# Three groups of degree sums moved to TensorE, evictions put ahead of low stationary rows: a two-layer graph kernel on eight cores

## The chip, the cores and the metric

The kernel runs on one Trainium2 chip, as one program on all eight NeuronCores. Each core has TensorE (PE; its weight loads are PEld), VectorE (DVE), ScalarE (ACT), GpSimd (POOL) and SyncE (SP), all with queues of their own, and sixteen DMA engines. The metric is the time of one execution on the device, in microseconds, of the slowest core.

## The reference

The adjacency matrix `adj` has 4096 x 4096 elements and is sparse by value only; it is handled as a dense f32 matrix. `x` has 4096 x 256.

```python
# layer 0
deg  = jnp.sum(adj, axis=1)
dinv = (deg + 1.0) ** (-0.5)
aug  = dinv[:, None] * (adj + jnp.eye(n)) * dinv[None, :]
x    = layernorm(x + relu(aug @ x @ weight))
# layer 1
attn_a = sigmoid(concat([adj @ x, x]) @ Wa.T + ba)      # attn_b likewise with Wb
h      = x @ W_sa
scores = (h @ a_sa[0, :256])[:, None] + (h @ a_sa[0, 256:])[None, :]
e      = where(adj != 0, exp(-leaky_relu(scores, 0.01)), 0)
x_a    = e / (sum(e, axis=1) + 1e-5) @ h
x_b    = adj @ (x @ W_gcnb) + b_gcnb
out    = layernorm(x + sigmoid(attn_a * x_a + attn_b * x_b))
```

## The kernel before, in words

**Work per core.** Every core computes the whole of layer 0 for all 4096 nodes (it needs all of them as neighbours), and its own 512 rows of layer 1. The rows are rolled so that a core's own rows come first. The 4096 nodes are 32 tiles of 128 and 8 chunks of 512.

**Phases and units.** Layer 0 is `adj @ y` with `y = x @ weight` scaled by `dinv`. The scaled `y` of a tile is the stationary operand, and a block of `adj` (tile by chunk) is the moving one. A tile can only be used when its degree is known, so the tiles go in 11 phases (`PHASES`): phases 0 to 7 have two tiles each, phases 8 and 9 four, phase 10 eight. `plan()` writes out one list of units, numbered through; all engines walk this list. A unit of kind L takes two tiles (in phase 10 four) against one chunk. In phases 0 to 7 units 2 to 9, 10 to 18, 19 to 27 and so on form a phase; phase 8 begins with unit 73, phase 9 with 90, phase 10 with 108. Units of kind Y make a batch of `y`; A and E belong to layer 1 and stand in phase 10 only.

**f32 in three products.** Both operands are split in a high and a low part. ScalarE makes the high part of a unit's block (`high`, L1045), VectorE the low part (`low`, L713), and TensorE does 12 matmuls with 512 columns for a unit of two tiles: high x high, high x low, low x high, for two halves of the 256 features (L571). The stationary rows of a tile are made alike: ScalarE makes the high rows (`stationary_high`, L1054), VectorE the low rows (`stationary_low`, L759).

**Banks and evictions.** The L units take the PSUM banks `bank_l` and `bank_a` in turn (one pair for each, one bank for a half). A unit can start when VectorE has evicted the bank's last content, that of the unit two before (`keep`, L727, two halves; in phase 0 it is ScalarE, L1123). VectorE's loop over the units is, in this order: `low(u)`, the half sums below (phase 0), the low stationary rows of the next phase where they are due (`STA_LOW`: for two-tile phases and for phase 8 all in the last unit of the phase before), `keep_upto(u.n - 2)`, degrees where due. TensorE waits for all the stationary rows of a phase ahead of its first unit.

**Degrees.** A tile's degree is the sum of a row of `adj`. It comes from three sources: whole rows that ScalarE sums in pieces (L1030; these pieces are loaded through ScalarE's own DMA queue, L1013, four buffers), column sums of blocks that were loaded anyway, added up by POOL (`left_sum`, L1202), and for chunk 0 and some others by TensorE or VectorE. The degrees end in a narrow matmul (`left_degrees`, one column for a tile), a copy or add on VectorE, and a power on POOL (`roots`, L1211). For phases 0 and 1 it is chunk 0 that matters: its blocks for 18 tiles lie in nine groups (`START_GROUPS`), in two halves of 256 columns. VectorE adds the nine groups of each half into one sum (`half_sum`, L841, then two folds, L846 and L848), those of the second half spread over units 2 to 7 (`SECOND_SUMS_AT`), and `left_degrees(1)` behind unit 7 reads the folded sum (L600).

**Diagonals.** `adj + eye` is made by POOL (`diagonal`, L1189) on the block that holds the diagonal, one unit ahead of its use; ScalarE waits for it before the high part.

**Loads.** SP issues the blocks (`load_block`, L473) in the order of the units into six places; a place is free when the old block's low part is made and POOL has summed it. In the same queue are the transfers of `xt` (L451), which wait for the low part of a unit whose buffer they overwrite.

Of the kernel before, what the change touches and what calls it, by code (L numbers as in the profile page):

```python
# [30 lines left out]
P = 128  # L31
TILES = N // P
# [59 lines left out]
EARLY_Y = 2  # L92
# [29 lines left out]
SECOND_LOADS = [2, 0, 1, 3, 4, 5, 6, 7, 8]  # L122
SECOND_SUMS_AT = [0, 0, 0, 1, 1, 2, 3, 4, 5]


# [141 lines left out]
def two_layers(nc, x, xt, rows, blocks, first, own, w0, w_sa, w_sat, a_cols, w_gc, b_gc, w_sum, w_self, b_ab, eye, out):  # L267
    with ExitStack() as ctx:
# [249 lines left out]
        def _(pe):  # L518
# [19 lines left out]
            def unit(u):  # L538
# [4 lines left out]
                if u.n > START[0]:  # L543
                    pe.wait_ge(lo_ready, u.n + 1)
                for h in range(H):
                    if u is UNITS[-1] and h == 0:
# [47 lines left out]
            def left_degrees(k):  # L594

                a, b = PHASES[k]
                if k < 2:
                    pe.wait_ge(half_summed[k], 3)
                    for t in range(a, b):
                        ins = pe.matmul(bank_t[0][:, t - a:t - a + 1], start_sum[:, (t - a) * P:(t - a + 1) * P], ones[:, 0:1],  # L600
                                        start=True, stop=True)
                    ins.then_inc(left_done, 1)
                    return
# [5 lines left out]
                for t in range(a, b):  # L609
# [6 lines left out]
                    if by_pe:  # L616
# [3 lines left out]
                        for n, row in enumerate(parts):  # L620
                            ins = pe.matmul(bank_t[0][:, t - a:t - a + 1], row, eye_sb[:, 0:1],
                                            start=not by_pool and n == 0, stop=n == len(parts) - 1)
                ins.then_inc(left_done, 1)

            def y_batch(u):
# [44 lines left out]
            for k in range(LAST):  # L670
                if k:
                    pe.wait_ge(sta_ready, PHASES[k][1] // 2)
                units = UNITS[START[k]:START[k + 1]]
                for j, u in enumerate(units):
                    if u.kind == "Y":
                        y_batch(u)
                    else:
                        unit(u)
                    if k == SETUP and j == len(units) - 2:
                        score_setup()  # L680
                    if j == len(units) - LEFT_AT[k]:
                        left_degrees(k + 1)
            pe.wait_ge(sta_ready, TILES // 2)
            for q, u in enumerate(UNITS[START[LAST]:]):
# [25 lines left out]
        def _(dve):  # L710
# [28 lines left out]
            def degrees(k):  # L739
                a, b = PHASES[k]  # L740
                if k < 2:
                    dve.wait_ge(left_done, k + 1)
                    ins = dve.tensor_copy(degp1[:, a:b], bank_t[0][:, 0:b - a])
                else:
                    dve.wait_ge(row_done, ROWS_UPTO[k])
                    dve.tensor_reduce(degp1[:, a:b], deg_parts[:, a:b, :], AX_X, ALU.add)
                    dve.drain()
                    dve.wait_ge(left_done, k + 1)
                    ins = dve.tensor_tensor(degp1[:, a:b], degp1[:, a:b], bank_t[0][:, 0:b - a], ALU.add)  # L749
# [76 lines left out]
            def half_sum(h, g):  # L826
# [15 lines left out]
                if g <= 2:  # L842
                    ins.then_inc(half_summed[h], 1)
                if g == len(START_GROUPS) - 1:
                    dve.drain()
# [21 lines left out]
            for k in range(LAST):  # L867
                units = UNITS[START[k]:START[k + 1]]
                for u in units:
                    if u.n > START[0]:  # L870
                        low(u)
                    if k == 0:
                        for g in range(len(START_GROUPS)):
                            if SECOND_SUMS_AT[g] == u.n - START[0]:
                                half_sum(1, g)
                    for quarter, before in enumerate(STA_LOW[AHEADS[k]]):
                        if u.n == START[k + 1] - before:
                            stationary_low(k + 1, quarter)
                    keep_upto(u.n - 2)
                    if u.n == START[SETUP] + 6:  # L880
# [294 lines left out]
        def _(pool):  # L1175
# [63 lines left out]
            for k in range(LAST):  # L1239
                for u in UNITS[START[k]:START[k + 1]]:  # L1240
                    for soon in UNITS[u.n + 1:u.n + 2]:
                        if soon.diagonal and soon.k in range(2, LAST):
# [74 lines left out]
```

## Time and profile before

| | us |
|---|---|
| median of 3 runs | 567.65 (566.69 to 567.96) |
| the profiled execution | 567.99 |
| span of its slowest core (core 3) | 566.2 |
| spans of the other cores | 560.8 to 566.0 |

| engine of core 3 | busy us | share of the span |
|---|---|---|
| TensorE matmul | 508.9 | 90% |
| TensorE weight load | 420.2 | 74% |
| VectorE | 465.2 | 82% |
| ScalarE | 320.3 | 57% |
| GpSimd | 270.3 | 48% |

All times are counted from the first instruction of the core (the span's start). In a timeline a row is: start in us, length in us, engine, line of the kernel, operation, output <- inputs, shape, count, and in brackets the idle time of the engine ahead of it with what ended this idle time. A matmul's end is modelled and lies over the start of the next. The chain of waits is followed back from the last instruction; its rows are start, length, what.

### The profile page before, as it was taken

Reading aid. Unit: us, or ns where it says so; the run is one execution under the profiler, and the core shown is the slowest. Engines: PE = TensorE matmul, PEld = TensorE weight load, DVE = VectorE, ACT = ScalarE, POOL = GpSimd, SP = SyncE. Lnnn points to the kernel's source line nnn. Section 1 sums busy time; section 2 is a strip of 40 time slices with the busy share of each in tenths; the row PEclk is TensorE's granted clock in tenths of the full one; section 3 lists DMA queues with packets and bytes.
Section 4 is the critical chain, followed back from the end, with each engine's and each line's share of the span. In section 5 each row is a group of like instructions: output and inputs, shape, how many; then the busy total and the mean of one; then the engine's idle time right before and its main releaser. Section 6 shows DMA issues by size and latency. Waiting matters only on the chain.

```text
span 566.2 us, 6836 instructions; the slowest of 8 cores (560.8 to 566.2 us)
## 1 busy us (share of the span) xinstructions
PE 508.9 (90%) x2326; PEld 420.2 (74%) x2326; DVE 465.2 (82%) x646; ACT 320.3 (57%) x449; POOL 270.3 (48%) x205
## 2 busy tenths in 40 slices
PE   3079999799999999979999999999899999988894
PEld 3058777678888887858888888887688777866683
DVE  2798797698999999898688668489989999898835
ACT  2145875637692858645381575254868395856601
POOL 0182949598989989394071210045341634426001
PEclk9578999799999999979999999999999999999798
DMA  8999987997998799848658619984065383320000
GB/s 244 336 302 285 317 241 213 320 306 252 270 316 298 185 332 300 294 161 273 201 183 261 235 41 333 322 301 141 21 223 193 109 211 111 113 74 1 1 0 37
DMA packets 32674, 118.35 MB, mean 209 GB/s; under 512 B 4096, under 2 KB 5632, under 8 KB 29056
## 3 DMA queue, kind: packets, MB, share of 16 engines
q1 hardware_dynamic: 23424, 88.29, 46.9%
q10 hardware_dynamic: 9216, 29.63, 18.2%
q8 instruction: 18, 0.29, 0.2%
q14 instruction: 16, 0.13, 0.1%
HBM read 117.38 MB, written 0.52 MB: 208 GB/s over the span
## 4 chain that ended last, share of the span: by engine, by line
PE 49%; issue 15%; DVE 11%; POOL 8%; POOLq 6%; DMA 4%; ACT 3%; SPq 1%; DVEq 1%; ACTq 0%
PE bank_a L571 22%; PE bank_l L571 21%; POOL deg_left L1219 5%; DVE part_lo L713 4%; POOLq L1206 4%; PE bank_e L637 3%; DVE sta_lo L759 3%; DMA stay<-in_first 2%; DMA pieces<-in_rows 2%; DVE agg L727 2%; POOLq L1204 2%; SPq L478 1%; PE bank_e L571 1%; POOL deg_left L1202 1%; ACT pieces L1090 1%
## 5 line engine op out<-in xcount | busy, mean ns | idle before, releaser
L713 DVE TENSOR_TENSOR part_lo<-raw,part_hi 128x1024 fp32r<-128x1024 f32 (+1 forms) x109 | 172.2, 1585 | 20.3 <-ACT part_hi L1045 19.8
L1045 ACT ACTIVATE part_hi<-raw 128x1024 fp32r<-128x1024 f32 (+1 forms) x109 | 134.0, 1244 | 83.5 <-POOL raw L1189 20.1
L1202 POOL TENSOR_TENSOR deg_left<-deg_left,raw 128x512 f32<-128x512 f32 (+1 forms) x92 | 158.7, 1725 | 14.7 <-issue 6.0
L571 PE MATMUL bank_l<-part_hi,sta_hi 128*128 128x512 f32 x288 | 116.9, 406 | 13.1 <-DVE part_lo L713 9.3
L571 PE MATMUL bank_a<-part_hi,sta_hi 128*128 128x512 f32 x272 | 108.8, 400 | 11.6 <-DVE agg L727 6.3
L571 PE MATMUL bank_l<-part_hi,sta_lo 128*128 128x512 f32 x288 | 114.7, 399 | 0.0
L571 PE MATMUL bank_l<-part_lo,sta_hi 128*128 128x512 f32 x288 | 114.7, 399 | 0.0
L571 PE MATMUL bank_a<-part_hi,sta_lo 128*128 128x512 f32 x272 | 107.0, 393 | 0.0
L571 PE MATMUL bank_a<-part_lo,sta_hi 128*128 128x512 f32 x272 | 107.0, 393 | 0.0
L1219 POOL TENSOR_TENSOR deg_left<-deg_left,nodes 128x256 f32<-128x256 f32 x32 | 35.9, 1150 | 102.2 <-ACT deg_left L1072 102.2
L571 PEld LDWEIGHTS bank_l<-part_hi,sta_hi 128*128 128x128 f32 x288 | 55.7, 194 | 26.5 <-DVE part_lo L713 10.7
L571 PEld LDWEIGHTS bank_a<-part_hi,sta_hi 128*128 128x128 f32 x272 | 51.9, 191 | 26.1 <-issue 14.7
L1030 ACT ACTIVATE pieces<-pieces 128x1024 f32<-128x1024 f32 (+3 forms) x64 | 60.8, 950 | 9.5 <-DMA pieces<-in_rows 7.8
L571 PEld LDWEIGHTS bank_l<-part_hi,sta_lo 128*128 128x128 f32 x288 | 55.6, 193 | 12.2
L571 PEld LDWEIGHTS bank_l<-part_lo,sta_hi 128*128 128x128 f32 x288 | 55.8, 194 | 11.2
L727 DVE TENSOR_TENSOR agg<-bank_l,agg 128x512 f32<-128x512 f32 x84 | 54.5, 682 | 10.1 <-PE bank_l L571 9.1
L571 PEld LDWEIGHTS bank_a<-part_hi,sta_lo 128*128 128x128 f32 x272 | 51.8, 190 | 11.2
L571 PEld LDWEIGHTS bank_a<-part_lo,sta_hi 128*128 128x128 f32 x272 | 51.9, 191 | 10.5
L727 DVE TENSOR_TENSOR agg<-bank_a,agg 128x512 f32<-128x512 f32 x74 | 48.2, 681 | 9.2 <-PE bank_a L571 9.2
L1211 POOL TENSOR_TENSOR dinv<-degp,half 128x2 f32<-128x2 f32 (+2 forms) x11 | 14.7, 1336 | 85.4 <-DVE degp L749 65.3
L571 PE MATMUL bank_e<-part_hi,sta_hi 128*128 128x512 f32 x80 | 33.0, 412 | 4.4 <-DVE part_lo L713 4.4
L1189 POOL TENSOR_TENSOR raw<-raw,eye_sb 128x128 f32<-128x128 f32 x30 | 22.9, 784 | 28.2 <-DMA raw<-in_blocks 14.7
(128 smaller groups left out, 674.9 us busy)
## 6 DMA issues: line engine op xcount, KB each, us to landing
raw<-in_blocks SPq DMA_DIRECT2D x84, 512.0 KB, 6.9
pieces<-in_rows ACTq DMA_DIRECT2D x50, 512.0 KB, 7.1
raw<-in_blocks SPq DMA_DIRECT2D x16, 1024.0 KB, 7.6
raw<-in_own SPq DMA_DIRECT2D x8, 1024.0 KB, 4.9
nodes<-in_xt SPq DMA_DIRECT2D x6, 512.0 KB, 7.8
nodes<-in_first SPq DMA_DIRECT2D x6, 512.0 KB, 12.7
pieces<-in_first SPq DMA_DIRECT2D x4, 512.0 KB, 11.4
stay<-in_first SPq DMA_DIRECT2D x4, 512.0 KB, 14.5
```

The lines of the kernel that those rows point to most:

```text
L571: ins = pe.matmul(banks[h][:], sta[:, s, h * P:(h + 1) * P], mov[:, cols], start=first and n == 0, stop=last and n == len(order) - 1)
L637: ins = pe.matmul(banks_of(u)[j // 2][:, (j % 2) * D:(j % 2 + 1) * D], sta[:, at], mov[:, h, :], start=h == 0 and m == 0, stop=h == H - 1 ...
L713: dve.tensor_tensor(made(part_lo, u), source(u), made(part_hi, u).bitcast(F32), ALU.subtract).then_inc(lo_ready, 1)
L727: dve.tensor_tensor(agg[:, u.i, h, :], banks[h][:], agg[:, u.i, h, :], ALU.add).then_inc(kept[h], 1)
L759: ins = dve.scalar_tensor_tensor(out=sta_lo[:, slot_of(t), :], in0=nodes[:, t, :], scalar=dinv[:, t:t + 1], in1=sta_hi[:, slot_of(t), :].b ...
L1030: act.activation(piece, piece, ACT.Copy, accum_out=deg_parts[:, st, w:w + 1]).then_inc(row_done, 1)
L1045: act.activation(made(part_hi, u), source(u), ACT.Copy).then_inc(hi_ready, 1)
L1189: ins = pool.tensor_tensor(square, square, eye_sb[:], ALU.add)
L1202: ins = pool.tensor_tensor(to, p, q, ALU.add)
L1206: pool.drain()
L1211: pool.tensor_tensor(dinv[:, a:b], degp1[:, a:b], half[:, 0:b - a], ALU.pow).then_inc(dinv_ready, 1)
L1219: pool.tensor_tensor(val[:, r, :], val[:, r, :], nodes[:, RT * c + r, :], ALU.add).then_inc(added, 1)
```

## The change

- The second halves of groups 6, 7 and 8 of chunk 0 (`PE_GROUPS`) are no longer added by VectorE. TensorE sums them itself: `start_degrees` takes each 128 x 128 block as stationary operand against one column of ones, into `bank_t[0]` for the phase's first tile and `bank_e[0]` for the second. Group 6 stands behind unit 6, groups 7 and 8 behind unit 7 (`PE_SUMS_AT`). VectorE folds after group 5. `left_degrees(1)` adds the folded sum to the same two columns, and two copies take them out.
- In VectorE's loop `keep_upto(u.n - 2)` stands ahead of `stationary_low`.
- TensorE's wait for the stationary rows stands in the unit, behind the wait for the low part, in units of chunk 0, and asks for the rows of this unit's own tiles.
- POOL adds a diagonal two units ahead.

```diff
@@ -121,6 +121,8 @@
 SECOND_SUMS_AT = [0, 0, 0, 1, 1, 2, 3, 4, 5]
+PE_GROUPS = (6, 7, 8)
+PE_SUMS_AT = (4, 5, 5)
@@ -542,6 +544,8 @@ (tensor, unit)
                 if u.n > START[0]:
                     pe.wait_ge(lo_ready, u.n + 1)
+                    if u.kind == "L" and u.i == 0:
+                        pe.wait_ge(sta_ready, u.tiles[1] // 2)
@@ -597,8 +601,8 @@ (tensor, left_degrees)
                     for t in range(a, b):
-                        ins = pe.matmul(bank_t[0][:, t - a:t - a + 1], start_sum[:, (t - a) * P:(t - a + 1) * P], ones[:, 0:1],
-                                        start=True, stop=True)
+                        to = bank_t[0][:, t - a:t - a + 1] if k == 0 else (bank_t[0], bank_e[0])[t - a][:, 0:1]
+                        ins = pe.matmul(to, start_sum[:, (t - a) * P:(t - a + 1) * P], ones[:, 0:1], start=k == 0, stop=True)
@@ -622,6 +626,19 @@ (tensor)
+            def start_degrees(g):
+                pairs = START_GROUPS[g]
+                pe.wait_ge(half_in[1][g], 16)
+                if g == PE_GROUPS[0]:
+                    pe.wait_ge(y_kept, EARLY_Y)
+                    pe.wait_ge(deg_ready, 1)
+                at = pairs_at(pairs, 1)
+                for q in range(2 * len(pairs)):
+                    for r, bank in enumerate((bank_t[0], bank_e[0])):
+                        block = at[:, q // 2, (q % 2) * HALF + r * P:(q % 2) * HALF + (r + 1) * P]
+                        pe.matmul(bank[:, 0:1], block, ones[:, 0:1], start=g == PE_GROUPS[0] and q == 0, stop=False)
@@ -668,8 +685,6 @@ (tensor, phases)
-                if k:
-                    pe.wait_ge(sta_ready, PHASES[k][1] // 2)
@@ -678,9 +693,12 @@
+                    if k == 0:
+                        for g, at in zip(PE_GROUPS, PE_SUMS_AT):
+                            if at == j:
+                                start_degrees(g)
                     if j == len(units) - LEFT_AT[k]:
                         left_degrees(k + 1)
-            pe.wait_ge(sta_ready, TILES // 2)
@@ -740,7 +758,11 @@ (vector, degrees)
-                    ins = dve.tensor_copy(degp1[:, a:b], bank_t[0][:, 0:b - a])
+                    if k == 0:
+                        ins = dve.tensor_copy(degp1[:, a:b], bank_t[0][:, 0:b - a])
+                    else:
+                        dve.tensor_copy(degp1[:, a:a + 1], bank_t[0][:, 0:1])
+                        ins = dve.tensor_copy(degp1[:, a + 1:b], bank_e[0][:, 0:1])
@@ -841,7 +863,7 @@ (vector, half_sum)
-                if g == len(START_GROUPS) - 1:
+                if g == (PE_GROUPS[0] if h else len(START_GROUPS)) - 1:
@@ -871,12 +893,12 @@ (vector, units)
-                            if SECOND_SUMS_AT[g] == u.n - START[0]:
+                            if SECOND_SUMS_AT[g] == u.n - START[0] and g not in PE_GROUPS:
                                 half_sum(1, g)
+                    keep_upto(u.n - 2)
                     for quarter, before in enumerate(STA_LOW[AHEADS[k]]):
                         if u.n == START[k + 1] - before:
                             stationary_low(k + 1, quarter)
-                    keep_upto(u.n - 2)
@@ -1238,7 +1260,7 @@ (gpsimd, units)
-                    for soon in UNITS[u.n + 1:u.n + 2]:
+                    for soon in UNITS[u.n + 2:u.n + 3]:
                         if soon.diagonal and soon.k in range(2, LAST):
                             diagonal(soon)
```

## Rows read from the trace of the kernel before

**Rows 1.** View of the cores: span and mean granted clock of two of eight.
```profile
core 0: 562.0 us, clock 0.962
core 3: 566.2 us, clock 0.957
```

**Rows 2.** The page's chain of waits, shares by engine, core 3.
```profile
PE 49%; issue 15%; DVE 11%; POOL 8%; POOLq 6%; DMA 4%; ACT 3%; SPq 1%; DVEq 1%; ACTq 0%
```

**Rows 3.** Timeline of TensorE, core 3: instructions behind idle time.
```profile
85.59 0.47 PE L571 MATMUL bank_a<-part_hi,sta_hi 128*128 128x512 f32 x1 [1.45 <-DVE agg L727]
...
105.56 0.79 PE L571 MATMUL bank_l<-part_hi,sta_hi 128*128 128x512 f32 x1 [3.07 <-DVE part_lo L713]
...
245.54 0.77 PE L571 MATMUL bank_a<-part_hi,sta_hi 128*128 128x512 f32 x1 [3.40 <-DVE agg L727]
...
406.40 0.50 PE L571 MATMUL bank_l<-part_hi,sta_hi 128*128 128x512 f32 x1 [2.22 <-DVE part_lo L713]
```

**Rows 4.** Timeline of VectorE, core 3, at the change from phase 1 to 2.
```profile
81.89 2.95 DVE L759 SCALAR_TENSOR_TENSOR sta_lo<-nodes,dinv,sta_hi 128x256 fp32r<-128x256 f32 x2
84.77 1.28 DVE L727 TENSOR_TENSOR agg<-bank_a,agg 128x512 f32<-128x512 f32 x2
85.97 1.21 DVE L713 TENSOR_TENSOR part_lo<-nodes,part_hi 128x1024 fp32r<-128x1024 f32 x1
```

**Rows 5.** Chain of waits in order of time, core 3: start, length, what.
```profile
105.56 5.50 PE bank_l L571 x12
...
120.26 2.72 PE bank_l L571 x12
...
239.07 5.73 DVE sta_lo L759 x4
...
245.54 5.46 PE bank_a L571 x12
...
406.40 5.78 PE bank_l L571 x24
```

**Rows 6.** Timeline of VectorE, core 3: second-half adds of groups 7 and 8.
```profile
46.14 2.14 DVE L841 TENSOR_TENSOR agg<-agg,stay 128x1024 f32<-128x1024 f32 x1
...
49.92 1.23 DVE L841 TENSOR_TENSOR agg<-agg,stay 128x1024 f32<-128x1024 f32 x1 [0.51 <-issue]
```

**Rows 7.** Timeline of TensorE, core 3: left_degrees(1) and the next unit's start.
```profile
53.95 0.50 PE L600 MATMUL bank_t<-ones_r,agg 128*128 128x1 f32 x4
54.31 0.49 PE L571 MATMUL bank_l<-part_hi,sta_hi 128*128 128x512 f32 x1
```

**Rows 8.** Chain of waits, core 3: left_degrees(10), eight one-column matmuls.
```profile
333.22 1.68 PE bank_t L614 x16
```

**Rows 9.** Timelines of VectorE, POOL and TensorE, core 3, ahead of unit 10.
```profile
59.12 1.29 POOL L1202 TENSOR_TENSOR deg_left<-deg_left,raw 128x512 f32<-128x512 f32 x1 [0.16 <-issue]
59.17 2.33 DVE L713 TENSOR_TENSOR part_lo<-stay,part_hi 128x1024 fp32r<-128x1024 f32 x1
61.60 0.47 PE L571 MATMUL bank_l<-part_hi,sta_hi 128*128 128x512 f32 x1 [0.64 <-issue]
```

**Rows 10.** Timeline of VectorE, core 3: first low row of phase 9.
```profile
285.32 1.13 DVE L759 SCALAR_TENSOR_TENSOR sta_lo<-nodes,dinv,sta_hi 128x256 fp32r<-128x256 f32 x1 [0.72 <-ACT sta_hi L1054]
```

**Rows 11.** Timelines of POOL, SP's queue and ScalarE, core 3, near unit 20.
```profile
86.14 1.79 POOL L1189 TENSOR_TENSOR raw<-raw,eye_sb 128x128 f32<-128x128 f32 x2 [0.16 <-issue]
87.20 0.33 SPq L451 DMA_DIRECT2D nodes<-in_xt  x1
88.00 1.06 ACT L1045 ACTIVATE part_hi<-raw 128x1024 fp32r<-128x1024 f32 x1 [3.88 <-issue]
```

**Rows 12.** Chain of waits, core 3: the piece of rows ahead of unit 24.
```profile
90.13 11.99 DMA pieces<-in_rows
```

**Rows 13.** Timeline of TensorE, core 0: behind idle time.
```profile
101.69 0.50 PE L571 MATMUL bank_l<-part_hi,sta_hi 128*128 128x512 f32 x1 [1.19 <-DVE part_lo L713]
...
241.66 0.76 PE L571 MATMUL bank_a<-part_hi,sta_hi 128*128 128x512 f32 x1 [4.13 <-DVE agg L727]
```

## Prediction

> **What bounds the kernel now.** I read five views. First the cores: they lie between 560.8 and 566.2 us, and the profiled core 3 is the slowest [rows 1]. The profiled execution took 567.99 us, 1.8 beyond that span; the median of the runs shown, 567.65, is 0.34 lower. Second the page's chain of waits: TensorE holds half of it, VectorE 11% [rows 2]. Third the timeline of TensorE, searched for idle time: from 40 to 404 us it has few holes, so each hole there is worth its length. Four end with an eviction (VectorE, L727): 1.45 us ahead of unit 18 and 3.40 ahead of unit 72 [rows 3], and two more of the same kind, 0.69 ahead of unit 27 (at 117.26) and 0.59 ahead of unit 45 (at 168.51). All stand at the end of a phase. One of 3.07 ends at 105.56 with a low part. Fourth the timeline of VectorE at those places: the eviction that TensorE waits for is queued behind the low stationary rows of the next phase (L759), two at 1.47 us each [rows 4], or, into phase 8, four in 5.73 [rows 5]. Fifth the chain in time: behind the holes of 3.07 and 3.40 a unit took 5.50 and 5.46 us for the usual 2.72, the lower of the two clock levels (1.2 for 2.4 GHz), while behind the 2.22 that end at 406.40 a unit of 24 matmuls took 5.78, only 0.34 above twice 2.72 [rows 5]. So the hole into phase 8 costs 3.40 + 2.74 = 6.1 us, the one at 105 costs 3.07 + 2.78 = 5.9.
>
> **TensorE's own sums (start).** Three adds leave VectorE, 1.2 to 2.1 us each [rows 6]. They bring nothing by going: the last of them began at 49.92 and two short folds follow, while TensorE came to the matmul that reads the folded sum only at 53.95, straight from unit 7 [rows 7]. In their place come 3 groups x 8 = 24 matmuls with one column. An f32 matmul stands as two records (two matmuls of L600 are x4). Four records took 54.31 - 53.95 = 0.36 us, 0.09 each; sixteen of the same shape took 1.68, 0.105 each [rows 8]. A group is sixteen records, so I take 48 x 0.105 = 5.0 us, with 4.3 as the lower bound. TensorE runs without a hole there, so they lie on its path: behind unit 6 and unit 7, ahead of left_degrees(1). That they wait for data is excluded: VectorE's add of the last group began at 49.92, so its load had landed, and TensorE comes to it some 5 us later. The second copy of the degrees costs about 0.1. What follows the degrees in turn (degree copy, POOL's root, ScalarE's high and VectorE's low rows, the low part of unit 10) moves with them; TensorE waited 0.64 for that low part [rows 9], and part of this wait is used up. Units 10 to 17 come 4.4 us later (3.6 to 5.0). VectorE, ScalarE and both DMA queues hang on those units and move along.
>
> The Trainium skill ("TensorE: Matmul & The Clock Gate", section "Back-to-back issue gap") gives about 60 cycles for a matmul of 1 to 64 columns. By that the 48 records would cost about 1.2 us (an estimate from that page), which would be rival 3 below; the records here are some four times dearer, and the sum goes by them.
>
> **Evictions ahead of the low rows.** In the last unit of a phase VectorE now does low part, eviction of the unit two before, low rows; then the first low part of the next phase. Behind the eviction, which waits for TensorE, are now queued the low rows and that low part, and TensorE needs both for the next phase's first unit. Count from the end of the unit two before the last: second half of the eviction 0.69 at most (half of 1.28, plus start), two low rows 2.95, low part 1.21, together 4.85 us; TensorE works on the last two units for 2 x 2.72 = 5.44 meanwhile [rows 4, 5]. That is covered, by 0.6. So the holes of 0.69 and 0.59 go. Into phase 2 VectorE is late for another reason: the low part of unit 19 ends where it did (87.10) plus 4.4, 91.5, while TensorE is ready at 84.14 + 4.4 + 2.83 = 91.4; it starts unit 19 at about 91.6, for 88.42 before: 3.2 later, so 1.2 of the 1.45 are won.
>
> Into phase 8 there are four low rows: 0.69 + 5.73 + 1.21 = 7.6 behind the end of unit 70 (245.54 - 3.40 - 2.72 = 239.4), so unit 73 starts at 247.05; TensorE is through with unit 72 at 244.86. A hole of 2.2 stays, by the row of 406.40 without the low clock but with 0.34 on the next unit. Before, unit 73 started at 251.0. Won: 3.6 us (1.1 if the clock falls after all).
>
> Into phase 9 a first low row of 1.13 now comes behind an eviction's wait [rows 10]. If the cover is the 0.6 found above, 0.5 of it shows; if VectorE is ahead, none. I take 0.2.
>
> **Diagonal two units ahead.** ScalarE stood 3.88 us ahead of unit 20, whose diagonal POOL reached only after the left sum of unit 18, at 86.14 to 87.93 [rows 11]. Now POOL does it before that sum. Behind a wait for its load the left sums of units 18 and later are queued; the load is issued some six blocks early, so I cost that at nothing (if it were late, POOL's sums, and so the loads that reuse the buffers, would move by the delay). ScalarE's rows then come at about 88.6, only 0.6 later than now although all else is 3 to 4 later.
>
> **The waits in the unit.** TensorE waits for stationary rows behind its low part's wait, and for two tiles instead of four. VectorE makes the low part after the rows, so the row wait is over by then: nothing.
>
> **The hole at 102.5.** It is a transfer: the piece of rows issued at 90.13 took 11.99 us, while SP, once it had issued the node transfer at 87.20, sent raw blocks from 87.6 on [rows 11, 12]. Now the piece goes out at about 90.8 and the raw blocks only behind unit 19's low part, from 91.9 on: it has less ahead of it. Landing at 102.5 or before is enough, since ScalarE (1.06), the high part (1.04) and the low part (1.23) then end by 105.8, and TensorE comes at 102.49 + 3.2 = 105.7. No wait, no low clock: unit 24 is done at about 108.5, for 110.85 before. So the 3.2 late turn into 2.3 early.
>
> **The sum, core 3:** +3.2, -5.5 (102.5), -0.69 - 0.59, -3.6, +0.2 = -7.0 us: span 559.2. Core 0 has no such stall (a hole of 1.19 at 101.69, 4.13 into phase 8 [rows 13]): +4.4 - 1.0 - 1.2 - 1.2 (a unit partly at the lower clock there) - 1.1 - 3.9 + 0.2 = -3.8, 558.2. So the slow kind of core still sets the time: 559.2 + 1.8 = 561.0 for an execution like the profiled one, 560.7 for the median. Between the two kinds of core the 4.2 us that arise by 105 are still there at the end (562.0 and 566.2), so what is won early is kept. For this case 558 to 563.5 (sums 4.3 to 5.0, the clock into phase 8).
>
> **Rivals.**
> 1. The transfer moves along: the piece shares its way with the same raw blocks and lands 3 us later too. Then the hole and the low clock at 105 stay, and the sum is +3.2 - 1.3 - 3.6 + 0.2 = -1.5: 566.2 us, at the edge of no change. For it: DMA is busy through the whole stretch, and ScalarE's queue and SP's run side by side. Against: the piece now leaves ahead of the raw blocks.
> The Trainium skill ("DMA: Bandwidth & Descriptors", section "Issuing engines are not separate DMA queues") says that transfers of all engines run on the same sixteen and interleave; by that the order of issue alone would protect the piece little. The 11.99 for a piece issued behind others agrees, no row shows the other order.
> 2. Slower: the eviction only hands the wait on. Place: VectorE's queue between the eviction and the next phase's first low part. A low part takes 1.21 as a rule, but 2.33 where POOL works beside it [rows 9]. Then 0.69 + 2.95 + 2.33 = 5.97 against 5.44: 0.5 at each of seven changes of phase, 3.5 in place of 2.7, and into phase 8 3.3 and the low clock, as now. The late low parts also hold the loads back, so that nothing is won at 102.5, and the 5.0 of TensorE's sums stay: 5.0 + 0.8 = +5.8, 573 us. It decides from a low part of 5.44 - 0.69 - 2.95 = 1.8 us on. Against: the rows right behind the low rows are 1.21 in the phases looked at.
> The Trainium skill ("GPSIMD Engine Reference", section "1. Specifications") has GpSimd share its SBUF interfaces with VectorE's instructions of two SBUF inputs, which low rows and low parts are; the 2.33 beside a POOL add agrees.
> 3. TensorE's sums cost next to nothing on the path (records cheaper than those of the degree matmuls, or a wait there that core 3 does not show). Then 102.5 is reached early, the piece goes out 2.9 earlier by the diagonal, and unit 24 ends about 5.4 earlier: -5.4 - 1.3 - 3.6 + 0.2 = -10: 557.5 us. Against: TensorE has no hole from 40 to 60.
>
> **How the numbers follow.** My forecast 0.62, rival 1 0.14, rival 2 0.12, rival 3 0.08, else 0.04. The range reaches to rivals 1 and 3: 557 to 567. About 0.2% is what a measurement here can tell from no change, 566.5 to 568.8. Faster: 0.62 + 0.08 + over half of rival 1 = 0.78; same: the rest of rival 1 and a part of the unknown, 0.09; slower: rival 2 and a little, 0.13.
>
> **What would show it.** Right: x16 groups of narrow matmuls of about 1.7 us between units 6, 7 and 8; unit 10 at about 66; no idle time <- L727 at the ends of phases 1, 2 and 4; into phase 8 a hole of about 2 that ends with a low part; unit 24 without a wait at full clock. Wrong: a hole of 3 at 105 still (rival 1); holes <- L713 at every change of phase (rival 2); unit 10 near 62 (rival 3).

## The result and the profile after

The changed kernel took 574.02 us (median, 573.18 to 576.17); the kernel before, run on the same chip, 567.17 (565.78 to 567.96). The ratio is 1.0123, with a 95% interval of 1.0106 to 1.0140: about 7 us slower, where 7 us faster was forecast. The profiled execution, from which the rows below are, took 576.17 us, 8.2 more than the profiled one before.

The page after, of its slowest core (7): the span, busy time by engine, and the shares of the chain of waits [rows 2]. In line numbers, the unit's matmuls moved from L571 to L575, the low part from L713 to L731, the eviction from L727 to L745, the low rows from L759 to L781; L640 are TensorE's new sums and L605 is `left_degrees`.

```profile
span 574.4 us, 6931 instructions; the slowest of 8 cores (564.8 to 574.4 us)
...
PE 519.0 (90%) x2374; PEld 429.4 (75%) x2374; DVE 458.0 (80%) x644; ACT 319.9 (56%) x449; POOL 270.3 (47%) x205
...
PE 43%; issue 16%; DVE 15%; DMA 7%; POOL 7%; POOLq 6%; ACT 3%; DVEq 1%; SPq 0%; ACTq 0%
```

The view of the cores after [rows 1]: they spread over 9.6 us, where it was 5.4 before. Core 0 ends 2.8 us later than before and core 3 7.2; core 5 (566.0 before) ends 0.8 earlier. Core 3 is no longer the last.

```profile
core 0: 564.8 us, clock 0.960
...
core 3: 573.4 us, clock 0.964
...
core 5: 565.2 us, clock 0.963
...
core 7: 574.4 us, clock 0.957
```

**The start.** Timeline of TensorE, core 3, after [rows 7, 8]:

```profile
51.03 0.28 PE L640 MATMUL bank_t<-ones_r,nodes 128*128 128x1 f32 x2
...
52.73 0.49 PE L575 MATMUL bank_a<-part_hi,sta_hi 128*128 128x512 f32 x1
...
55.59 0.28 PE L640 MATMUL bank_t<-ones_r,stay 128*128 128x1 f32 x2
...
59.08 0.36 PE L605 MATMUL bank_t<-ones_r,agg 128*128 128x1 f32 x2
...
59.53 0.49 PE L575 MATMUL bank_l<-part_hi,sta_hi 128*128 128x512 f32 x1
...
60.84 0.63 PE L575 MATMUL bank_l<-part_hi,sta_lo 128*128 128x512 f32 x1
...
63.40 0.63 PE L575 MATMUL bank_l<-part_hi,sta_lo 128*128 128x512 f32 x1
```

Group 6 took 52.73 - 51.03 = 1.70 us, groups 7 and 8 took 3.49: 5.19 together. Then seven matmuls of unit 8 follow each other by 0.43 us instead of 0.23. The trace shows no hole of TensorE there, and still it ran at the lower level. Table by stretch of core 3, after (columns: stretch, its length, busy time of PE, PEld, DVE, ACT, POOL, granted clock, DMA share, GB/s):

```profile
55.50:59.00 3.50, 3.50 (x34) 3.46 (x32) 0.00 (x0) 0.60 (x1) 0.00 (x0) 1.00 0.94 341
59.00:62.00 3.00, 3.00 (x14) 2.52 (x15) 1.36 (x3) 0.34 (x1) 1.99 (x2) 0.78 0.08 30
62.00:65.00 3.00, 3.00 (x10) 2.35 (x10) 2.40 (x3) 2.94 (x6) 2.70 (x3) 0.65 0.53 175
```

and the same stretches before:

```profile
55.50:59.00 3.50, 3.50 (x17) 2.85 (x17) 2.96 (x3) 3.50 (x8) 3.33 (x2) 1.00 0.97 319
59.00:62.00 3.00, 2.36 (x11) 1.69 (x10) 2.50 (x2) 2.59 (x5) 2.73 (x2) 1.00 1.03 330
62.00:65.00 3.00, 3.00 (x15) 2.45 (x14) 1.34 (x1) 3.00 (x6) 2.73 (x2) 1.00 0.94 317
```

The new sums go at the pace of their weight loads: 32 of them, one for each record, keep PEld busy for 3.46 of the 3.50 us. VectorE and POOL stand still from 55.5 to 59 and ScalarE nearly so, and the transfers that they would set free are missing in the next stretch (DMA share 0.08 for 1.03). Timelines of VectorE, POOL and ScalarE, core 3, after:

```profile
59.70 0.16 DVE L764 COPY degp<-bank_t 128x1 f32<-128x1 f32 x1 [8.40 <-PE bank_e L605]
...
60.01 1.62 POOL L1233 TENSOR_TENSOR dinv<-degp,half 128x2 f32<-128x2 f32 x1 [12.54 <-DVE degp L765]
...
61.66 0.91 ACT L1076 ACTIVATE sta_hi<-nodes,dinv 128x256 fp32r<-128x256 f32 x2 [5.28 <-POOL dinv L1233]
```

**At 105** the hole of core 3 [rows 3] is gone, at full clock: unit 24 starts at 107.48 without a wait.

**Into phase 5**, timelines of VectorE, POOL and TensorE, core 3, after:

```profile
168.76 0.69 DVE L745 TENSOR_TENSOR agg<-bank_a,agg 128x512 f32<-128x512 f32 x1 [0.29 <-PE bank_a L575]
169.37 2.83 DVE L781 SCALAR_TENSOR_TENSOR sta_lo<-nodes,dinv,sta_hi 128x256 fp32r<-128x256 f32 x2
172.12 2.33 DVE L731 TENSOR_TENSOR part_lo<-nodes,part_hi 128x1024 fp32r<-128x1024 f32 x1
174.37 1.28 DVE L745 TENSOR_TENSOR agg<-bank_l,agg 128x512 f32<-128x512 f32 x2
175.57 1.21 DVE L731 TENSOR_TENSOR part_lo<-raw,part_hi 128x1024 fp32r<-128x1024 f32 x1
...
172.07 3.51 POOL L1224 TENSOR_TENSOR deg_left<-deg_left,raw 128x512 f32<-128x512 f32 x2 [0.16 <-issue]
175.74 2.20 POOL L1224 TENSOR_TENSOR deg_left<-deg_left,raw 128x512 f32<-128x512 f32 x1 [0.16 <-issue]
...
175.20 0.47 PE L575 MATMUL bank_l<-part_hi,sta_hi 128*128 128x512 f32 x1 [1.04 <-DVE agg L745]
```

The hole ahead of the phase's last unit has gone and one ahead of the next phase's first unit has come. It ends with the next eviction, that of the last-but-one unit, which now stands behind eviction, low rows and low part. The low part takes 2.33, where it took 1.21 in its old place [rows 4]. This is no chance of one row. Before, with an eviction between the low rows and the low part, it took 1.21 on all eight cores into phases 2, 3 and 5 to 8 (1.7 into 4). After, directly behind the low rows, it takes 2.3 on all eight into phases 3 and 5 to 8 (1.5 into 2 and 4). The rows show what decides: POOL's add begins at 172.07, the low part at 172.12, and the low part takes 2.33; the next low part begins at 175.57, ahead of POOL's add at 175.74, and takes 1.21, while that add takes 2.20. Into phases 6 and 7 the holes are 0.82 and 0.87, into phase 3 it is 2.26.

**Into phase 8**, timelines of VectorE and TensorE, core 3, after [rows 5]:

```profile
245.62 0.69 DVE L745 TENSOR_TENSOR agg<-bank_a,agg 128x512 f32<-128x512 f32 x1 [0.16 <-PE bank_a L575]
246.22 5.83 DVE L781 SCALAR_TENSOR_TENSOR sta_lo<-nodes,dinv,sta_hi 128x256 fp32r<-128x256 f32 x4
251.98 2.30 DVE L731 TENSOR_TENSOR part_lo<-stay,part_hi 128x1024 fp32r<-128x1024 f32 x1
254.21 1.28 DVE L745 TENSOR_TENSOR agg<-bank_l,agg 128x512 f32<-128x512 f32 x2
...
255.03 0.56 PE L575 MATMUL bank_l<-part_hi,sta_hi 128*128 128x512 f32 x1 [4.01 <-DVE agg L745]
255.38 0.63 PE L575 MATMUL bank_l<-part_lo,sta_hi 128*128 128x512 f32 x1
```

The hole stays (4.01 for 3.40), and the lower clock behind it too: units 73 and 74 take 262.16 - 255.03 = 7.13 us for the usual 5.44.

### The profile page after: what moved, and what is told of

It is laid out like the page before. It is cut to its first block, busy times and chain, and to the rows that moved or that the text cites. A ratio compares the mean times of both kernels' runs of the same rounds, so it can differ in the third digit from the quotient of the medians.

```text
span 574.4 us, 6931 instructions; the slowest of 8 cores (564.8 to 574.4 us)
## 1 busy us (share of the span) xinstructions
PE 519.0 (90%) x2374; PEld 429.4 (75%) x2374; DVE 458.0 (80%) x644; ACT 319.9 (56%) x449; POOL 270.3 (47%) x205
## 4 chain that ended last, share of the span: by engine, by line
PE 43%; issue 16%; DVE 15%; DMA 7%; POOL 7%; POOLq 6%; ACT 3%; DVEq 1%; SPq 0%; ACTq 0%
PE bank_l L575 19%; PE bank_a L575 17%; DVE part_lo L731 7%; DMA raw<-in_blocks 4%; POOL deg_left L1241 4%; POOLq L1228 4%; DVE agg L745 3%; PE bank_e L654 3%; DVE sta_lo L781 2%; DMA pieces<-in_rows 2%; PE bank_e L575 2%; DMA raw<-in_first 2%; POOLq L1226 1%; DVE agg L863 1%; ACT part_hi L1067 1%
## 5 line engine op out<-in xcount | busy, mean ns | idle before, releaser
L731 DVE TENSOR_TENSOR part_lo<-raw,part_hi 128x1024 fp32r<-128x1024 f32 (+1 forms) x109 | 171.6, 1581 | 25.8 <-ACT part_hi L1067 25.0
L1224 POOL TENSOR_TENSOR deg_left<-deg_left,raw 128x512 f32<-128x512 f32 (+1 forms) x92 | 160.7, 1746 | 16.7 <-issue 5.9
L575 PE MATMUL bank_l<-part_hi,sta_hi 128*128 128x512 f32 x288 | 117.9, 410 | 17.5 <-DVE agg L745 8.0
L575 PE MATMUL bank_l<-part_lo,sta_hi 128*128 128x512 f32 x288 | 115.8, 403 | 0.0
L575 PE MATMUL bank_l<-part_hi,sta_lo 128*128 128x512 f32 x288 | 115.4, 401 | 0.0
L575 PE MATMUL bank_a<-part_hi,sta_hi 128*128 128x512 f32 x272 | 108.4, 398 | 6.6 <-DVE part_lo L731 6.5
L575 PE MATMUL bank_a<-part_lo,sta_hi 128*128 128x512 f32 x272 | 107.4, 395 | 0.0
L575 PE MATMUL bank_a<-part_hi,sta_lo 128*128 128x512 f32 x272 | 107.4, 395 | 0.0
L1241 POOL TENSOR_TENSOR deg_left<-deg_left,nodes 128x256 f32<-128x256 f32 x32 | 33.5, 1075 | 109.9 <-ACT deg_left L1094 109.9
L575 PEld LDWEIGHTS bank_l<-part_hi,sta_hi 128*128 128x128 f32 x288 | 56.1, 195 | 33.1 <-DVE part_lo L731 18.4
L575 PEld LDWEIGHTS bank_a<-part_hi,sta_hi 128*128 128x128 f32 x272 | 52.1, 191 | 19.5 <-issue 5.2
L575 PEld LDWEIGHTS bank_l<-part_hi,sta_lo 128*128 128x128 f32 x288 | 56.3, 196 | 12.4
L575 PEld LDWEIGHTS bank_l<-part_lo,sta_hi 128*128 128x128 f32 x288 | 56.2, 195 | 11.2
L575 PEld LDWEIGHTS bank_a<-part_hi,sta_lo 128*128 128x128 f32 x272 | 51.9, 191 | 11.1
L745 DVE TENSOR_TENSOR agg<-bank_l,agg 128x512 f32<-128x512 f32 x84 | 54.5, 682 | 6.9 <-PE bank_l L575 5.6
L575 PEld LDWEIGHTS bank_a<-part_lo,sta_hi 128*128 128x128 f32 x272 | 51.9, 191 | 10.7
L745 DVE TENSOR_TENSOR agg<-bank_a,agg 128x512 f32<-128x512 f32 x74 | 48.4, 682 | 10.5 <-PE bank_a L575 10.5
L731 DVE TENSOR_TENSOR part_lo<-nodes,part_hi 128x1024 fp32r<-128x1024 f32 (+1 forms) x18 | 25.0, 1391 | 13.9 <-ACT part_hi L1067 13.9
```

The lines of the kernel that those rows point to most:

```text
L575: ins = pe.matmul(banks[h][:], sta[:, s, h * P:(h + 1) * P], mov[:, cols], start=first and n == 0, stop=last and n == len(order) - 1)
L731: dve.tensor_tensor(made(part_lo, u), source(u), made(part_hi, u).bitcast(F32), ALU.subtract).then_inc(lo_ready, 1)
L745: dve.tensor_tensor(agg[:, u.i, h, :], banks[h][:], agg[:, u.i, h, :], ALU.add).then_inc(kept[h], 1)
L1224: ins = pool.tensor_tensor(to, p, q, ALU.add)
L1241: pool.tensor_tensor(val[:, r, :], val[:, r, :], nodes[:, RT * c + r, :], ALU.add).then_inc(added, 1)
```

## The experiments

Each row of this table is one profiled execution. For each of the eight cores I took from TensorE's timeline where a unit starts, counted from the start of unit 2; the row is the median over the cores, less the same of the kernel before, in us. The stretches between the columns are what is compared, and those around units 19 to 28 with care: e5, e6 and e12, whose code is alike up to there, stand at -0.8, -2.2 and -4.3 at unit 26 and at -0.7, -1.5 and -3.2 at unit 28.

| kernel | unit 8 | 9 | 10 | 19 | 26 | 28 | 64 | 75 | 108 |
|---|---|---|---|---|---|---|---|---|---|
| changed kernel | +5.7 | +7.4 | +6.9 | +5.3 | +3.5 | +5.3 | +7.6 | +7.9 | +7.9 |
| e1 sums back | -0.1 | -0.1 | -0.1 | -1.6 | -2.2 | -2.4 | -0.1 | +0.6 | +0.6 |
| e2 order back | +5.7 | +7.5 | +7.0 | +6.4 | +3.2 | +6.9 | +6.1 | +6.0 | +5.9 |
| e3 both back | 0.0 | 0.0 | 0.0 | -0.8 | -3.4 | +1.3 | +0.3 | 0.0 | 0.0 |
| e4 diagonal back | +5.7 | +7.2 | +6.6 | +6.3 | +7.4 | +7.6 | +8.4 | +9.2 | +9.1 |
| e8 sums alone | +5.9 | +7.9 | +7.3 | +7.3 | +6.8 | +6.8 | +6.8 | +7.8 | +7.8 |
| e7 low part first | +5.6 | +7.3 | +6.9 | +4.9 | +3.2 | +4.0 | +6.1 | +6.4 | +6.3 |
| e9 sums spread | +4.7 | +5.5 | +5.3 | +4.2 | +1.3 | +2.5 | +5.4 | +5.8 | +5.8 |
| e11 POOL short | +5.6 | +7.6 | +7.2 | +5.2 | +3.0 | +2.2 | +1.5 | +1.8 | +1.8 |
| e5 early order | 0.0 | 0.0 | -0.1 | -1.3 | -0.8 | -0.7 | -1.1 | -1.0 | -1.0 |
| e6 split rows | -0.2 | -0.1 | -0.2 | -1.5 | -2.2 | -1.5 | -1.6 | -3.9 | -3.9 |
| e10 e6, diagonal one ahead | -0.4 | -0.3 | -0.4 | -0.3 | +0.5 | +0.7 | +0.3 | -2.7 | -2.7 |
| e12 e6, new order into 8 | -0.1 | -0.1 | -0.2 | -1.6 | -4.3 | -3.2 | -2.8 | -5.4 | -5.4 |

Times are compared by their ratio to the kernel before on the same chip; e9 to e11 ran on one where that took 569.85 us.

**The edits taken apart.** In e1 VectorE adds all nine groups:

```diff
-PE_GROUPS = (6, 7, 8)
-PE_SUMS_AT = (4, 5, 5)
+PE_GROUPS = ()
+PE_SUMS_AT = ()
...
-                if g == (PE_GROUPS[0] if h else len(START_GROUPS)) - 1:
+                if g == len(START_GROUPS) - 1:
```

> The changed kernel with VectorE adding all nine groups again; eviction order, diagonal two ahead and the waits stay changed. Theory: TensorE's sums cost 6 to 7 us at the start (5.2 of records on the path and a later degree chain), and the hole at 105 went by the diagonal two ahead, so it stays away: 574.0 - 6.5 = 567.5 us. Rival: that hole went because all units were late there (the piece of rows had more time to land); then it comes back with its low clock (5.5): about 573 us.

568.1 us, ratio 1.0015 (0.9995 to 1.0034): 6 us gone with the sums, the number of the theory. Its other half did not hold: a hole of 1.7 to 3.2 us stands ahead of unit 24 on five of the eight cores, on four of them with the lower clock behind it, where the changed kernel has no lower clock there on any.

In e2 the eviction goes behind the low rows again:

```diff
-                    keep_upto(u.n - 2)
                     for quarter, before in enumerate(STA_LOW[AHEADS[k]]):
                         if u.n == START[k + 1] - before:
                             stationary_low(k + 1, quarter)
+                    keep_upto(u.n - 2)
```

> The changed kernel with keep_upto behind the low rows again; TensorE's sums and all else stay changed. Theory: the new order costs some 6 us from phase 3 to phase 8 (core 3 goes from -0.4 to +5.8 against the kernel before): about 568 us, holes ahead of a phase's first unit <- the next eviction gone, holes of 0.6 and 3.4 ahead of a phase's last units back. Rival: the order is neutral and VectorE is late through the start alone: 573 to 574 us.

574.02 us, 1.0108 (1.0077 to 1.0139): the rival's number. But the order isn't idle; it gives and takes. From unit 28 to 75 the old order gains 0.9 here where the changed kernel loses 2.6; between units 26 and 28 it loses 3.7 where the changed kernel loses 1.8.

e3 makes both of these edits:

> Only the diagonal two ahead and the waits in the unit stay changed. Theory: both costs are gone and the gain at 105 stays: 574.0 - 6.5 - 6 = 561.5 us, faster than the kernel before. Rival: the diagonal alone does nothing: 567 us, as before.

567.82 us, 0.9995 (0.9976 to 1.0015): the rival. What the diagonal wins by unit 26 (3.4 us) is lost by unit 28. Timelines of ScalarE, VectorE and TensorE, core 1 of e3:

```profile
108.01 1.06 ACT L1063 ACTIVATE part_hi<-raw 128x1024 fp32r<-128x1024 f32 x1 [3.64 <-DMA raw<-in_blocks]
108.98 0.90 ACT L1072 ACTIVATE sta_hi<-nodes,dinv 128x256 fp32r<-128x256 f32 x2
...
110.99 2.90 DVE L777 SCALAR_TENSOR_TENSOR sta_lo<-nodes,dinv,sta_hi 128x256 fp32r<-128x256 f32 x2
113.81 1.28 DVE L745 TENSOR_TENSOR agg<-bank_a,agg 128x512 f32<-128x512 f32 x2
...
114.63 0.76 PE L575 MATMUL bank_a<-part_hi,sta_hi 128*128 128x512 f32 x1 [4.17 <-DVE agg L745]
```

The next block hasn't landed; behind it in ScalarE's queue wait the high rows of phase 3, behind these VectorE's low rows, behind these the eviction. Here the new order helps: e1, the same kernel but for the order, has nothing of this loss.

In e4 the diagonal is one unit ahead again:

```diff
-                    for soon in UNITS[u.n + 2:u.n + 3]:
+                    for soon in UNITS[u.n + 1:u.n + 2]:
```

> The changed kernel with the diagonal one unit ahead again. Theory: the hole at 105 with its low clock comes back: 574 + 5.5 = 579.5 us. Rival: the diagonal has no part in it, 574 us.

577.8 us, 1.0190 (1.0153 to 1.0228), 3.8 more than the changed kernel. Between units 19 and 26 this kernel loses 1.1 where the changed one gains 1.8: the diagonal does shorten that stretch, by 3 here and not by 5.5. One pair is rough: over all profiles the stretch changes by -3.2 to +0.5 in the ten kernels with the diagonal two ahead (mean -1.8) and by -0.5 to +1.1 in the four with it one ahead (mean +0.4), so some 2 us. The lower clock stands in that stretch on 19 of 80 cores with two and on 15 of 32 with one: rarer, not gone.

e8 is the kernel before with TensorE's sums alone:

> The kernel before with TensorE's sums alone (eviction order, diagonal and waits as before). Theory: unit 10 comes 6.9 us later by the median over the cores, as with all four edits, and nothing gives it back: 567.5 + 7 = about 574.5 us, up to 577 if the late diagonal costs more here. Rival: TensorE is late at a place where the kernel before waits anyway (the hole at 105), which swallows up to 3 us of it: 571 us.

575.64 us, 1.0133 (1.0114 to 1.0152). The +7.3 of unit 10 are still there, as +6.8, at unit 64. No later wait swallows them; the sums alone are the slowdown, and the other three edits together change the time by nothing clear (e1).

**Why unit 9 comes 7.4 late for 5.2 of records.** Unit 8 starts 5.7 late, and unit 9 another 1.7. I first took this for a wait: VectorE makes the low part of unit 9 behind the copy of the degrees. In e7 it makes it ahead:

```diff
                     if u.n > START[0]:
                         low(u)
+                    if u.n == START[1] - 1:
+                        degrees(1)
...
-                    if u.n == START[k + 1] - AHEADS[k]:
+                    if k and u.n == START[k + 1] - AHEADS[k]:
                         degrees(k + 1)
```

> The changed kernel, in which VectorE makes the low part of unit 9 ahead of the copy of the degrees and not behind it. Theory: the hole of 1.4 ahead of unit 9 is that place in VectorE's queue; unit 9 starts straight behind the sums, unit 10 then waits for its own low part, 0.7 to 1.4 us earlier than now: 572.9 us. Rival: only the degrees set unit 10 and nothing is won: 574.0 us.

575.42 us, 1.0130 (1.0108 to 1.0152), unit 9 at +7.3, unit 10 at +6.9: that theory fell. Timelines of VectorE and TensorE, core 3 of e7: the low part is there at 54.9, and unit 8 is slow all the same.

```profile
53.66 1.23 DVE L731 TENSOR_TENSOR part_lo<-raw,part_hi 128x1024 fp32r<-128x1024 f32 x1 [2.04 <-ACT part_hi L1069]
...
61.38 0.63 PE L575 MATMUL bank_l<-part_hi,sta_hi 128*128 128x512 f32 x1
```

e9 spreads the groups, so that fewer narrow matmuls stand in a row:

```diff
-PE_SUMS_AT = (4, 5, 5)
+PE_SUMS_AT = (3, 4, 5)
```

> The changed kernel with TensorE's three groups spread: one each behind units 5, 6 and 7 instead of one behind 6 and two behind 7. Theory: the granted clock fell to 0.5 behind 4 us of one-column matmuls in a row (59 to 64 us, TensorE without a hole), which made unit 8 1.7 us longer; with 1.7 us of them at a time the clock stays and unit 9 comes 5.2 to 5.7 us later than in the kernel before instead of 7.4: 572.4 us. Rival: the sums cost what they cost in records and the clock falls anyway: 574.0 us.

575.29 us, 1.0098 (1.0071 to 1.0125): the time can't tell it from the changed kernel. The traces can. Matmuls of 128x512 that took 0.60 to 0.66 us between 48 and 72 us, by core: none on all eight before and in e1; 6 to 11 on all eight in the changed kernel (8, 6, 8, 7, 6, 8, 11, 6); 6, 7 and 7 on three cores and none on five in e9. Within e9 the price stands by itself: unit 8 takes 4.4 us on the three cores and 2.9 on the five, 1.5 us for some 7 matmuls at 0.20 more each. It doesn't all last: from unit 9 to unit 10 the five take 4.5 us, with a wait of 0.74 for the low part of unit 10, and the three 3.6 to 3.7 without one, so some 0.6 of the 1.5 are left at unit 10. That e9 is 1.0 ahead of the changed kernel at unit 8 already is not the clock's doing, and I did not trace it.

**Why the new order costs after phase 3.** In e11 POOL's sums around the changes of phase take two columns, and the rest of these degree sums is left out:

```diff
+                if any(START[k] - 4 <= u.n <= START[k] + 1 for k in range(3, 9)):
+                    to, tile = to[:, 0:2], [b[:, 0:2] for b in tile]
```

> The changed kernel, in which POOL's left sums of the last four and first two units around the changes into phases 3 to 8 take two columns only (the rest of these degree sums is left out). Theory: the low part behind the low rows takes 2.3 us beside POOL; without POOL it takes 1.2, and the holes of 0.8 to 1.0 ahead of phases 5, 6 and 7 go, those into 3 and 8 shrink by 1.1 each: 4 to 5 us less, 569.5 us. Rival: the low rows alone make VectorE late, POOL has no part in it: 574.0 us.

571.22 us, 1.0036 (1.0016 to 1.0056), 0.9% or 5 us under the changed kernel. From unit 28 to 64 it gains 0.6, where the changed kernel loses 2.3. Core 3 of e11 holds both cases. POOL had no work at the change into phase 5, and had fallen behind into its full sums at the change into phase 7. Timelines of VectorE, POOL and TensorE:

```profile
164.67 0.87 DVE L781 SCALAR_TENSOR_TENSOR sta_lo<-nodes,dinv,sta_hi 128x256 fp32r<-128x256 f32 x2
165.46 1.22 DVE L731 TENSOR_TENSOR part_lo<-nodes,part_hi 128x1024 fp32r<-128x1024 f32 x1
...
212.41 2.58 DVE L781 SCALAR_TENSOR_TENSOR sta_lo<-nodes,dinv,sta_hi 128x256 fp32r<-128x256 f32 x2
214.91 2.32 DVE L731 TENSOR_TENSOR part_lo<-nodes,part_hi 128x1024 fp32r<-128x1024 f32 x1
...
168.77 3.72 POOL L1226 TENSOR_TENSOR deg_left<-deg_left,raw 128x512 f32<-128x512 f32 x2 [7.41 <-DMA raw<-in_blocks]
...
211.97 2.74 POOL L1226 TENSOR_TENSOR deg_left<-deg_left,raw 128x512 f32<-128x512 f32 x2 [3.24 <-DMA raw<-in_blocks]
214.86 3.51 POOL L1226 TENSOR_TENSOR deg_left<-deg_left,raw 128x512 f32<-128x512 f32 x2 [0.16 <-issue]
...
166.58 0.39 PE L575 MATMUL bank_a<-part_hi,sta_hi 128*128 128x512 f32 x1
...
217.98 0.47 PE L575 MATMUL bank_l<-part_hi,sta_hi 128*128 128x512 f32 x1 [0.78 <-DVE agg L745]
```

Rows and low part take 2.1 us without POOL and no hole follows; beside POOL they take 4.8, and 0.78 of hole comes. The other cores say the same. Into phase 3 the low part takes 1.2 on all eight, and the hole ahead of unit 28, 1.5 to 2.3 us on all eight in the changed kernel, is gone on all eight (0.1 at most). Into phase 5 it takes 1.2 on two cores and neither has a hole; it takes 2.3 on the other six, with holes of 0.8 to 1.0 on four and 0.2 on two. Into phase 8 POOL works again and a hole of 3.83 stays. The shorter sums also set blocks free earlier, so not all of the 5 us need be VectorE's.

**Versions that keep what helps.** e5: sums back, diagonal two ahead, the new order in phases 1 and 2 alone (the edit is shown against e3).

```diff
+                    if k < 3:
+                        keep_upto(u.n - 2)
                     for quarter, before in enumerate(STA_LOW[AHEADS[k]]):
...
                     keep_upto(u.n - 2)
```

> VectorE sums all nine groups, diagonal two ahead; the eviction stands ahead of the low rows only in phases 1 and 2 (rows of phases 2 and 3), behind them from phase 3 on. Theory: the order wins where the low rows wait for late high rows (into phases 2 and 3) and costs where VectorE has no such wait (phases 5 to 8, +3 to +4 us by the medians over the cores), so this keeps the one without the other: 568 - 3.5 = about 564.5 us. Rival: the order does nothing anywhere that lasts, since transfers set the pace later: 568 us.

565.38 us, 0.9956 (0.9940 to 0.9972): faster than both. From unit 28 to 75 it loses nothing (-0.7 to -1.0) where e1 loses 3.0.

e6: in addition the last two low rows of phase 8 are made behind its first unit's low part. TensorE's wait in the unit, for two tiles only, is what allows this.

```diff
-                        if u.n == START[k + 1] - before:
+                        if u.n == START[k + 1] - before and (k != 7 or quarter < 2):
                             stationary_low(k + 1, quarter)
                     keep_upto(u.n - 2)
+                    if u.n == START[8]:
+                        stationary_low(8, 2)
+                        stationary_low(8, 3)
```

> As the kernel with the early evictions, and of the four low rows into phase 8 the last two are made behind the first unit's low part and the eviction there. Theory: the hole of 4.1 ahead of phase 8's last-but-one unit is VectorE's four low rows in one go (5.73); with two of them it is about 1, a hole of up to 2 stays ahead of the second unit of phase 8, and the lower clock behind the long hole goes: 2 to 4 us under that kernel, about 561.5 us. Rival: VectorE's work is only moved and the wait with it: the same as that kernel, 564.5 us.

562.33 us, 0.9894 (0.9875 to 0.9914): 6 us under the kernel before, the fastest seen along with e12. Timelines of VectorE and TensorE, core 3 of e6:

```profile
235.21 2.95 DVE L777 SCALAR_TENSOR_TENSOR sta_lo<-nodes,dinv,sta_hi 128x256 fp32r<-128x256 f32 x2
238.08 1.28 DVE L745 TENSOR_TENSOR agg<-bank_a,agg 128x512 f32<-128x512 f32 x2
...
241.61 1.91 DVE L777 SCALAR_TENSOR_TENSOR sta_lo<-nodes,dinv,sta_hi 128x256 fp32r<-128x256 f32 x2
243.44 2.32 DVE L731 TENSOR_TENSOR part_lo<-stay,part_hi 128x1024 fp32r<-128x1024 f32 x1
...
238.90 0.47 PE L575 MATMUL bank_a<-part_hi,sta_hi 128*128 128x512 f32 x1 [2.24 <-DVE agg L745]
245.82 0.50 PE L575 MATMUL bank_l<-part_hi,sta_hi 128*128 128x512 f32 x1 [1.21 <-DVE part_lo L731]
```

The two holes together (3.45) are about as long as the one of 3.40 [rows 3]. But units 64 to 75 gain 2.3 us by the medians: between 235 and 270 us every core before has 5 to 11 matmuls of 0.60 to 0.66 us, in e6 three cores have 7 and five none. In e10 and e12, which split the rows too, no core and one core have them. Behind two shorter holes the clock mostly stays at the upper level.

e10 is e6 with the diagonal one unit ahead (the edit of e4):

> The kernel with early evictions and split low rows (562.3 us), but the diagonal one unit ahead as before. Theory: the diagonal two ahead wins some 2 us at unit 24 by the medians, of which the late degrees of phase 3 take a part back: 563.5 to 564.5 us. Rival: all of it is taken back there, 562.3 us.

565.62 us, 0.9935 (0.9911 to 0.9960), 0.4% above e6, with intervals that just overlap; the diagonal is likely worth some 2 us once the order keeps them.

e12 is e6 with the new order into phase 8 too (`if k < 3 or k == 7`):

> The kernel with early evictions and split low rows, and the eviction ahead of the low rows in phase 7 too (where two low rows are left). Theory: the hole of 1.3 to 2.2 ahead of phase 7's last unit goes, one of about 1.0 ahead of phase 8's first comes, as into phases 5 to 7 of the changed kernel: 0.5 to 1 us less, ratio to before 0.9885 instead of 0.9894. Rival: the wait is moved by a unit and costs the same or more, 0.9894 or above.

562.09 us, 0.9894 (0.9867 to 0.9920): the rival. The wait is moved by a unit and costs the same.

## Why the prediction was wrong, step by step

The sum for core 3 against the medians over the cores of the profiled execution, stretch by stretch:

| stretch | forecast | measured |
|---|---|---|
| to unit 10 | +4.4 | +6.9 |
| units 10 to 19 | -1.2 | -1.6 |
| units 19 to 26 (the hole at 105) | -5.5 | -1.8 |
| units 26 to 28 (into phase 3) | -0.7 | +1.8 |
| units 28 to 64 (into phases 4 to 7) | -0.6 | +2.3 |
| units 64 to 75 (into phase 8) | -3.6 | +0.3 |
| units 75 to 108 (into phase 9) | +0.2 | 0.0 |
| sum | -7.0 | +7.9 |

The sum is off by 14.9 us: 9.3 from unit 26 to 75, where the evictions were to win, 3.7 at the hole at 105, 2.5 at TensorE's sums, and 0.6 the other way.

**TensorE's sums: right in kind, a term too small.** The price of a record held (5.19 for 5.0), and so did it that nothing is won on VectorE. e8 shows that the whole cost stays to the end. Rival 3 (nearly free) is out. Two things show in the 2.5 by which unit 10 comes later than forecast. The step left out the lower clock behind the narrow matmuls, 1.5 us on unit 8, of which some 0.6 are left at unit 10 (e9). And it took part of the wait ahead of unit 10 as used up; on the five cores of e9 without the lower clock unit 10 still waits 0.74 for its low part, where it was 0.41 to 0.70 before, so none of it was used up there. What is left of the 2.5 beyond these two is not traced.

The Trainium skill ("TensorE: Matmul & The Clock Gate", section "Back-to-back issue gap") gives the about 60 cycles that the prediction quoted, 0.025 us at 2.4 GHz, for an isolated matmul of 1 to 64 columns; the rows show 0.11 us for each of the 48 records (5.19 / 48), some four times as much, each with a weight load of its own, and the measurement decides.

**Into phase 2: right in the number.** 1.6 us for 1.2. It takes two of the edits: with the diagonal one ahead 0.3 are won there (e4), with the old order 0.6 (e2).

**Diagonal and the hole at 105: right on core 3, wrong in what it is worth.** On core 3 the lag fell from 5.4 us at unit 19 to 0.3 at unit 26, by 5.1 for 5.5, and rival 1 did not come. Two things failed. I took the long hole for a mark of one kind of core; before, holes of 2.6 to 3.1 stood there on cores 3, 5 and 7, in e6 holes of 2.6 and 3.5 stand on cores 1 and 4. So the median gain is 1.8: those three cores gain 4.9 to 7.1 in this stretch, the other five 0.5 to 3.2. And "what is won early is kept" was read off the cores' ends; by e3 it isn't kept where the next block and phase 3's high rows are late.

**Evictions ahead of the low rows: the step that failed most.** It was to win 6.1 us with phases 2 and 8; by e2 the time is the same without it. (The loss into phase 3 also hangs on the diagonal: with it one ahead it is 0.2 and not 1.8, e4.) "Covered, by 0.6" rested on a count that ended with the low part. The next phase's first unit also needs the next eviction, that of the last-but-one unit, which VectorE reaches only behind the low part. By the rows of phase 5: 0.61 from the eviction's start to its end, 2.75 for the rows, 2.25 for the low part, 0.8 to the end of the next eviction's first half: 6.4 against 5.4, which is the hole of 1.04. I also priced the low part at 1.21, its length behind an eviction; directly behind the low rows, where the change puts it, it takes 2.3. Rival 2 had named that price (2.33, decisive from 1.8 on), and 2.30 to 2.34 came into phases 3 and 5 to 8. That its 573 us is close to 574 is luck all the same: it put the wait on the low part, kept the hole at 105 and priced the sums at 5.0.

**Into phase 8: wrong for the same two reasons.** 2.2 without the low clock was forecast; with the low part at 2.30 and the next eviction it is 4.01, with the low clock.

**The waits in the unit, and phase 9:** 0.0 into phase 9 for the 0.2 forecast. The waits alone have no run, so that they cost nothing is not shown by itself; in e6 they are what the split stands on.

## What to carry to other kernels

When an instruction is moved ahead in a queue, follow everything behind it up to the last thing the waiting engine needs, not only the first; here the count stopped one instruction short. A duration is the price of a place: the same low part took 1.21 us behind an eviction and 2.3 directly behind the low rows, with POOL's adds beside both, so a moved operation must be priced by a row from the place that it moves to. Moving work to the engine that sets the time needs a wait on that engine to pay for it, and narrow matmuls cost it a weight load each, and here also its clock behind them.

## What the runs showed of the hardware that was not expected

- TensorE's clock fell to its lower level behind one-column matmuls with no idle time of the engine in the trace: granted clock 1.00 from 55.5 to 59, 0.78 and 0.65 in the two stretches after. It fell on all eight cores of the changed kernel, and on 47 of 48 over the six kernels where two groups stand in a row (changed, e2, e4, e7, e8, e11), but on three of eight where they stand one by one (e9).
- Two low rows took 0.87 us with POOL idle and 2.58 beside its adds, a low part 1.22 and 2.32. The Trainium skill ("SBUF — State Buffer", section "SBUF: two separate sides") has VectorE and GpSimd take one pair of ports in turn, each for a whole instruction, when VectorE reads two inputs from SBUF; the steps of 1.1 us on one low part and 1.7 on two low rows agree, and so do the rows into phase 5, where whichever of the two began first ran at its short length.
